# The attention's down projections as three fp16 products in place of fp32 ones

### Which function is being tuned?

```python
# _reference_tuple_inner, called with x = _layernorm(x after the first FFN)
h = (x - mu) * jax.lax.rsqrt(var + LN_EPS) * ln_scale + ln_bias   # 128 features
c_q = h @ w_down_q.T       # 64 latents
c_kv = h @ w_down_kv.T     # 64 latents
q = (c_q @ w_up_q.T) ...   # 16 heads of 64
k = (c_kv @ w_up_k.T) ...
v = (c_kv @ w_up_v.T) ...
```

### What was edited?

The down weights are loaded once, and split into an fp16 high and an fp16 low part by four small ACT copies and four small DVE subtractions in the last turn of the first FFN. In the block of the latents, DVE instead of ACT applies scale and bias from PSUM to h32; ACT copies h32 to fp16 (hh_hi); POOL subtracts to get the low part (hh_lo); and PE makes each product as three fp16 products added in PSUM. The norm chain's six operations ahead of a step are cut in two threes around the new DVE operation. Two small weight loads fall away.

```diff
-        wdn = sb("w_down_twice", [P, 2, 2, DH])
+        wd2 = sb("wd2", [P, 2, 3, P], F16)
...
-            for r in range(2):
-                act.dma_start(wdn[:, 0, r, :], wdq).then_inc(s_small, 16)
-                act.dma_start(wdn[:, 1, r, :], wdkv).then_inc(s_small, 16)
+            act.dma_start(st_dn[:, 0:64], wdq).then_inc(s_small, 16)
+            act.dma_start(st_dn[:, 64:128], wdkv).then_inc(s_small, 16)
...
+        def down_high(act, n):
+            k, r = n // 2, n % 2
+            nc.scalar.copy(wd2[:, k, 0, 64 * r:64 * r + 64], st_dn[:, 64 * k:64 * k + 64]).then_inc(s_dnh, 1)
+
+        def down_low(v, n):
+            k, r = n // 2, n % 2
+            v.wait_ge(s_dnh, n + 1)
+            nc.vector.tensor_tensor(wd2[:, k, 1, 64 * r:64 * r + 64], st_dn[:, 64 * k:64 * k + 64],
+                                    wd2[:, k, 0, 64 * r:64 * r + 64], ALU.subtract).then_inc(s_dnl, 1)
...
+                            elif first:
+                                if k in (4, 5, 6, 7):
+                                    down_high(act, k - 4)
...
                         if first and last:
+                            for k in range(4):
+                                after_[9 + k].append(lambda k=k: down_low(v, k))
...
                 for q in range(NQ + 1):
-                    some_norm(6)
+                    some_norm(3)
                     if q < NQ:
+                        v.wait_ge(s_yT, q + 1)
+                        if q >= 2:
+                            v.wait_ge(s_hlo, q - 1)
+                        nc.vector.tensor_scalar(h32[:, q % 2, :], ps[:, q % 2, :], lnsb[:, 0:1], lnsb[:, 1:2],
+                                                ALU.mult, ALU.add).then_inc(s_h32, 1)
+                        some_norm(3)
+
                         v.wait_ge(s_yn, q + 1)
...
+            @block.gpsimd
+            def _(pool):
+                for q in range(NQ):
+                    pool.wait_ge(s_h32, q + 1)
+                    pool.wait_ge(s_hhi, q + 1)
+                    if q >= 2:
+                        pool.wait_ge(s_lat, 3 * (q - 1))
+                    nc.gpsimd.tensor_tensor(hh_lo[:, q % 2, :], h32[:, q % 2, :], hh_hi[:, q % 2, :],
+                                            ALU.subtract).then_inc(s_hlo, 1)
...
-                    act.wait_ge(s_yT, q + 1)
+                    act.wait_ge(s_h32, q + 1)
...
-                    nc.scalar.activation(h32[:, q % 2, :], ps[:, q % 2, :], ACT.Identity, scale=lnsb[:, 0:1],
-                                         bias=lnsb[:, 1:2]).then_inc(s_h32, 1)
+                    nc.scalar.copy(hh_hi[:, q % 2, :], h32[:, q % 2, :]).then_inc(s_hhi, 1)
...
-                    pe.wait_ge(s_h32, q + 1)
+                    pe.wait_ge(s_hlo, q + 1)
...
                     for k in range(2):
-                        nc.tensor.matmul(ps[:, bank + k, :], wdn[:, k].rearrange("p r n -> p (r n)"), h32[:, q % 2, :],
-                                         start=True, stop=True).then_inc(s_lat, 1)
+                        for m, (w_, a_) in enumerate(((0, a_hi), (0, a_lo), (1, a_hi))):
+                            last = nc.tensor.matmul(ps[:, bank + k, :], wd2[:, k, w_, :], a_, start=(m == 0), stop=(m == 2))
+                        last.then_inc(s_lat, 1)
                     for j in range(4):
-                        last = nc.tensor.matmul(ps[:, bank + 2, DH * j:DH * j + DH], h32[:, q % 2, P * j:P * j + P], wdn[:, 1, 0, :],
-                                                start=(j == 0), stop=True, skip_group_check=True)
+                        cols = slice(P * j, P * j + P)
+                        for m, (a_, w_) in enumerate(((a_hi, 0), (a_hi, 1), (a_lo, 0))):
+                            last = nc.tensor.matmul(ps[:, bank + 2, DH * j:DH * j + DH], a_[:, cols], wd2[:, 1, w_, 0:DH],
+                                                    start=(j == 0 and m == 0), stop=(m == 2), skip_group_check=True)
```

More of the change, by code:

```diff
@@ L125, in build @@
         st_o = carve(PAIRS * D)
+        st_dn = carve(2 * P)
         st_r = carve(E)
@@ L133, in build @@
         s_wch, s_wcr = sem("wc_hi_done"), sem("wc_read")
-        s_uph, s_upl = sem("up_hi_done"), sem("up_lo_done")
+        s_uph, s_upl, s_dnh, s_dnl = sem("up_hi_done"), sem("up_lo_done"), sem("down_hi_done"), sem("down_lo_done")
         s_rt = sem("rtemp_done")
@@ L197, in latent_out_product @@
         def latent_out_product(pe):
-            pe.wait_ge(s_small, 144)
+            pe.wait_ge(s_small, 112)
             for hh in range(2):
@@ L747, in _ @@
                     if first:
-                        v.wait_ge(s_small, 144)
+                        v.wait_ge(s_small, 112)
                         nc.vector.reciprocal(rtemp[:], rtemp[:]).then_inc(s_rt, 1)
@@ L786, in build @@
         h32 = carve(2 * 512).rearrange("p (s n) -> p s n", s=2)
+        hh_hi = carve(2 * 512, F16).rearrange("p (s n) -> p s n", s=2)
+        hh_lo = carve(2 * 512, F16).rearrange("p (s n) -> p s n", s=2)
         assert area_at[0] <= 2 * 2 * S
         s_yr, s_yn, s_yT = sem("y_residual"), sem("yn_done"), sem("yT_done")
-        s_h32 = sem("h32_done")
+        s_h32, s_hhi, s_hlo = sem("h32_done"), sem("hT_hi"), sem("hT_lo")
         s_lat, s_lhi, s_llo = sem("latents_product"), sem("latents_hi"), sem("latents_lo")
@@ L868, in _ @@
                     bank = 2 + 3 * (q % 2)
-                    pe.wait_ge(s_h32, q + 1)
+                    pe.wait_ge(s_hlo, q + 1)
                     if q >= 2:
                         pe.wait_ge(s_llo, 3 * (q - 1))
+                    a_hi, a_lo = hh_hi[:, q % 2, :], hh_lo[:, q % 2, :]
                     for k in range(2):
-                        nc.tensor.matmul(ps[:, bank + k, :], wdn[:, k].rearrange("p r n -> p (r n)"), h32[:, q % 2, :],
-                                         start=True, stop=True).then_inc(s_lat, 1)
+                        for m, (w_, a_) in enumerate(((0, a_hi), (0, a_lo), (1, a_hi))):
+                            last = nc.tensor.matmul(ps[:, bank + k, :], wd2[:, k, w_, :], a_, start=(m == 0), stop=(m == 2))
+                        last.then_inc(s_lat, 1)
                     for j in range(4):
-                        last = nc.tensor.matmul(ps[:, bank + 2, DH * j:DH * j + DH], h32[:, q % 2, P * j:P * j + P], wdn[:, 1, 0, :],
-                                                start=(j == 0), stop=True, skip_group_check=True)
+                        cols = slice(P * j, P * j + P)
+                        for m, (a_, w_) in enumerate(((a_hi, 0), (a_hi, 1), (a_lo, 0))):
+                            last = nc.tensor.matmul(ps[:, bank + 2, DH * j:DH * j + DH], a_[:, cols], wd2[:, 1, w_, 0:DH],
+                                                    start=(j == 0 and m == 0), stop=(m == 2), skip_group_check=True)
                     last.then_inc(s_lat, 1)
```

### What does the profiler show before the change?

The page is one execution under the profiler, slowest core; times in us unless marked ns, Lnnn a source line. Parts: engine busy times, 40 slices in busy tenths (PEclk is TensorE's granted clock), DMA queues, the critical chain, the costliest instruction groups (busy, mean ns, idle before and its releaser), DMA issues. The chain is left out here.

```text
span 1777.4 us, 48752 instructions
## 1 busy us (share of the span) xinstructions
PE 1654.8 (93%) x19328; PEld 1064.8 (60%) x19328; DVE 1498.8 (84%) x3079; ACT 1238.5 (70%) x1743; POOL 1306.5 (74%) x914
## 2 busy tenths in 40 slices
PE   3999778999999999999999999999999999967999
PEld 2666533666666666666666666666666666644666
DVE  4888878999998999999999989999999999846763
ACT  3343354888888888888888888888888888863332
POOL 1555424888888888888888888888888888743545
PEclk9999887999999999999999999999999999997999
DMA  6333211111122211111111122111111112102334
GB/s 199 100 100 103 57 36 37 37 38 38 37 47 49 53 37 38 38 38 38 38 37 38 44 56 49 38 37 38 38 37 38 38 38 47 27 2 82 116 108 125
DMA packets 65633, 97.27 MB, mean 55 GB/s; under 512 B 11776, under 2 KB 24064, under 8 KB 65152
## 3 DMA queue, kind: packets, MB, share of 16 engines
q1 hardware_dynamic: 62320, 93.23, 20.1%
q10 hardware_dynamic: 3088, 0.92, 0.2%
HBM read 41.29 MB, written 2.36 MB: 25 GB/s over the span
## 5 line engine op out<-in xcount | busy, mean ns | idle before, releaser
L1176 POOL TENSOR_TENSOR area<-area 128x1024 f16<-128x1024 f32 (+1 forms) x512 | 833.1, 1645 | 159.7 <-ACT area L1144 137.4
L1070 DVE TENSOR_REDUCE area<-ps 128x1 f32<-128x512 f32 x1024 | 669.2, 686 | 60.1 <-PE ps L950 52.3
L1142 ACT ACTIVATE area<-ps 128x1024 f16<-128x1024 f32 x512 | 524.6, 1025 | 233.8 <-PE ps L977 232.9
L996 PE MATMUL ps<-cv_all,area 128*128 128x64 f16 x4096 | 458.7, 195 | 0.0
L994 PE MATMUL ps<-cv_all,area 128*128 128x65 f16 x4096 | 456.9, 193 | 1.5 <-POOL area L1176 1.5
L998 PE MATMUL ps<-cv_all,area 128*128 128x65 f16 x4096 | 455.3, 192 | 0.0
L996 PEld LDWEIGHTS ps<-cv_all,area 128*128 128x128 f16 x4096 | 381.3, 97 | 86.1
L994 PEld LDWEIGHTS ps<-cv_all,area 128*128 128x128 f16 x4096 | 384.1, 97 | 51.6 <-POOL area L1176 1.4
L976 PE MATMUL ps<-area 128*128 128x512 f16 x1024 | 390.2, 381 | 18.3 <-DVE area L1094 17.7
L950 PE MATMUL ps<-area 128*128 128x512 f16 x1024 | 395.0, 386 | 8.3 <-DMA area<-area 5.6
L977 PE MATMUL ps<-area 128*128 128x512 f16 x1024 | 389.0, 380 | 0.0
(11 more groups left out here) (157 smaller groups left out, 2416.1 us busy)
## 6 DMA issues: line engine op xcount, KB each, us to landing
area<-area SPq DMA_DIRECT2D x384, 128.0 KB, 2.4
area<-f_w_rows_in_dram SPq DMA_DIRECT2D x128, 256.0 KB, 3.3
xg<-in_x SPq DMA_DIRECT2D x4, 512.0 KB, 7.4
area<-in_wup SPq DMA_DIRECT2D x1, 2048.0 KB, 10.4
out_x<-xg SPq DMA_DIRECT2D x3, 512.0 KB, 4.5
cs<-in_rope SPq DMA_DIRECT2D x1, 1024.0 KB, 12.0
area<-area SPq DMA_DIRECT2D x64, 2.0 KB
area<-in_wo ACTq DMA_DIRECT2D x1, 512.0 KB, 6.9
```

Of the source, the lines that this page charges most:

```text
L996: nc.tensor.matmul(o[:, 0:DH], p_hi[:, s % 4, c:c + P], latents[:, DH + 1:CV], start=False, stop=False, skip_group_check=True)
L1070: nc.vector.tensor_reduce(mx[:, hd, kh, qt:qt + 1], bank, AX.X, ALU.max).then_inc(s_mr, 1)
L1142: nc.scalar.activation(p_hi[:, s % 4, :], sc, ACT.Exp, scale=0.125).then_inc(s_e16, 1)
L1176: nc.gpsimd.tensor_tensor(p_lo[:, s % 4, c0:], src[:, (s // 2) % 2, :], p_hi[:, s % 4, c0:], ALU.subtract).then_inc(s_pp, 1)
```

### How fast was the old version?

| what | value |
|---|---|
| time, median of 3 runs | 1781.48 us (1779.2 to 1781.82) |
| profiled execution, its own time | 1779.2 us |
| its span in the trace | 1777.4 us, mean granted TensorE clock 0.977 |
| busy in the span | PE 93%, DVE 84%, POOL 74%, ACT 70% |
| block of the latents | about 215 to 247 us of the span |

### What was expected?

No engine alone was taken to limit the block, but DVE's 28.6 us would become 34.2 in a block of 33. Terms 4 + 1 + 4.5 + 0.5 = 10 us gave 1791 us, range 1784 to 1797.

### Did it help?

The edit cost 0.62% of the run time.

| | before | changed |
|---|---|---|
| time, median | 1780.34 us (1777.53 to 1781.82, 6 runs) | 1790.97 us (1790.2 to 1792.49, 6 runs) |
| profiled execution, its span | 1779.2 us, 1777.4 us | 1791.68 us, 1789.9 us |
| block of the latents, from its first operation to the first product of the attention | 214.98 to 247.13: 32.2 us | 218.00 to 260.40: 42.4 us |
| the rest of the span | 1745.3 us | 1747.5 us |

The ratio of the times is 1.0062, with a 95% interval of 1.0049 to 1.0076: the change costs 10.6 us by the medians. The two profiled executions lie 12.5 us apart, and 10.3 of that are in the block of the latents.

The account below looks back on a forecast made before the run.

Parts of the forecast that it names:

- four terms: 4 us new DVE work, 1 us longer path, 4.5 us DVE waiting on POOL, 0.5 us weight splits; sum 10 us.
- The two large terms: In the block of the latents: 4 us from DVE's added operation and 4.5 us from DVE waiting while POOL subtracts.
- the smaller terms: 1 us once for the path from transposes to product, and 0.5 us for weight splits in the first FFN.
- The move of scale and bias to DVE: Block of the latents: 8 DVE operations of 695 ns add 5.6 us; the block grows by about 4 us.
- DVE stands still while POOL subtracts: Block of the latents: DVE's SBUF operations wait for POOL; half to all of 8 times 1 us lost, counted 4.5.
- The longer path from transposes to product: Block of the latents: an added copy and POOL subtraction take about 2 us once, of which 1 us is counted.
- Fp16 products in place of fp32 ones: PE in the block of the latents: somewhat shorter at most, and not what the block's end waits for.
- ACT's operation shorter by 1.5 us over the block: Block of the latents: 8 scale and bias operations of 796 ns become fp16 copies of about 608 ns.
- The split of the down weights in the first FFN: First FFN: the small splits of weights add 0.5 us.

### Why was the prediction right?

The prediction was 1791 us, a sum of 10 us made of four terms on 1781; measured were 1790.97 us against 1780.34 us, 10.6 us more. The main cause is that VectorE (DVE), one of three engines that were about equally busy in the block of the latents, got more work and was held up by GpSimd (POOL): its busy time in the block rose from 27.96 to 38.06 us, with 4.2 us idle before and 4.4 us after, and the block grew from 32.2 to 42.4 us. Of the 10.1 us of busy time 5.45 us came with the moved scale and bias and 4.65 us with POOL's subtractions. The two large terms were right in kind and nearly in size. That the whole sum came within 1 us is in part luck, as the smaller terms below were off both ways or can't be told from chance.

- **The move of scale and bias to DVE, predicted as 8 operations of 695 ns, 5.6 us, of which 4 us show.** Right. With this move alone, fp32 products kept and no POOL, the block took 36.8 us, 4.6 more, and the kernel 1785.12 us, 4.2 more than the 1780.95 us of the kernel before beside it. The operation was taken as long as a subtraction from PSUM; it took 805 ns, 6.4 us for eight. That did not show in full, since successive operations overlap at their ends: DVE's busy time rose by 5.45 us. The row by which DVE was called nearly full in the second half of the block, 11.26 of 12 us, is of its last 12 of 32 us; the sum doesn't use it.
- **DVE stands still while POOL subtracts, predicted as 4 to 8 us and counted as 4.5.** Right, and the term that decides between a slight and a clear loss. POOL's eight subtractions made in the same places, but into a tile that nobody reads, cost 3.7 us of block beside the same kernel without them (40.9 against 37.2 us), and the kernel took 1790.74 against 1785.49 us. In the changed kernel itself DVE's updates of the residual are 3.6 us busier than before (13.4 for 9.8) and one small norm operation 1 us. The term took half to all of eight steps to lose 1 us; five lose about 0.9 us each and three nothing. Why those three go free was not foreseen, and no run shows it.
- **The longer path from transposes to product, predicted as about 1 us once.** Small, as said, and only bounded. The changed kernel's block is 1.5 us longer than with POOL's subtractions made but not read; about 1 us of it is that DVE is held up in five steps of the changed kernel and in four of the other. That leaves about 0.5 us for the path, and the medians of the two kernels, 1790.97 and 1790.74 us, don't tell them apart. PE waits for POOL in seven steps of the changed kernel, 13.2 us in all, but DVE waits for what comes of PE's products only once, 0.6 us in the last step, and with PE's wait in place and the scale back on ACT the block is 37.0 us, so it isn't that wait which holds the steps.
- **Fp16 products in place of fp32 ones don't set the end, and with the fp16 copy were put at nothing.** Right but for a remainder. PE's busy time fell from 28.31 to 25.28 us in a block that grew. The copy and the split products, added to the moved operation without POOL's work, lengthened the block by 0.4 to 0.5 us, which the sum had nowhere.
- **ACT's operation shorter by 1.5 us over the block, left out of the sum.** Rightly left out: the operation is shorter by about as much as said (618 ns for 796), and nothing of it reaches the time, as ACT waits 12.6 us for DVE in the block.
- **The split of the down weights in the first FFN, predicted as 0.5 us.** Open. The block begins at 214.98 and 215.16 us in the two profiled kernels without the split, and at 215.36, 215.96, 216.31 and 218.00 us in the four with it. A cost between 0.4 and 1 us would fit the lower ones, but the changed kernel was already 1.3 us late at the fourth DVE product of the first FFN and 2.4 us late at the 14th, long before the split, so the chance in single profiles is larger than the term. The last turn of the first FFN, from one residual operation to the next around DVE's four small subtractions, took 21.07 and 21.28 us without the split and 21.52 to 21.94 us with it; the stretch ahead of it, with ACT's four copies, took 18.27 to 18.28 us in all six. That fits a cost of 0.2 to 0.9 us on DVE's side and none on ACT's, but one unchanged turn took between 20.48 and 21.90 us in the same six profiles, so it is not shown.

The granted TensorE clock fell in the block from 0.88 to 0.76 of full speed, a mix of the 2.4 and the 1.2 GHz level. At 239 us, after PE had waited 3.46 us for POOL, six products took 2.74 us at a granted clock of 0.50; at 233 us, after a wait of 3.15 us, six like ones took 1.47 us at 1.00, so the length of the wait alone does not tell which level follows. The lower clock cost nothing that shows, as DVE had no wait for PE in these steps: its idle time is in the first step, where it waits 2.1 us for the transposes, and at the last handover.

On the shared access the Trainium skill, in "SBUF — State Buffer", section "Who interferes with whom", says that VectorE and GpSimd share one pair of SBUF ports as an exclusive lock. The same section of the Trainium skill says that a VectorE operation with two SBUF inputs contends with a GpSimd operation that reads SBUF, one with at most one SBUF input outside the 2-port modes does not, and one in a 2-port mode, which a tensor_scalar can enter, contends, where whoever issues first gets the pair for the whole instruction and blocks the other. On the holding up the trace agrees: DVE's tensor_tensor from SBUF took 1.15 us beside POOL for 0.16 us alone, and its subtraction from PSUM, with one SBUF input, still took 0.69 us at 248.59 us beside POOL's operation of 248.21 us. On who goes first the recorded starts don't bear the rule out: at 232.06 and at 237.81 us a residual operation of DVE starts 0.05 us ahead of POOL's subtraction and still takes 1.29 us for 0.34.

### What carries over to other kernels?

Where three engines are about equally busy in a stretch, moving an operation from one to another can lengthen it by nearly the whole operation: look how much idle time the engine that gets it really has, apart from the waits that its dependences force on it, and price the move there (here 5.45 us more DVE work gave 4.6 us more block). Work given to an idle GpSimd isn't free when DVE works from SBUF beside it; price it by the trace's own pairs of POOL and DVE operations, and test it by letting GpSimd write where nobody reads. Leaving scale and bias on ScalarE saved 4.3 us of the 10.6 us; leaving GpSimd's subtraction out, and with it the low part of h from the result, saved 5.5 us.

### What did the runs show of the hardware?

The recorded starts don't tell who waits. In the changed kernel DVE's four residual operations begin at 242.82 and at 247.34 us, and POOL's subtraction 0.86 and 0.87 us later, the same within the rounding of the rows:

```profile
243.68 1.15 POOL L853 TENSOR_TENSOR area<-area 128x512 f16<-128x512 f32 x1 [4.67 <-ACT area L884]
248.21 1.25 POOL L853 TENSOR_TENSOR area<-area 128x512 f16<-128x512 f32 x1 [3.37 <-DVE area L825]
```

The first time the four took 2.10 us and POOL 1.15 us: DVE lost 1 us. The second time the four took 1.10 us and POOL 1.25 us: DVE lost nothing and POOL 0.1 us. Two steps that look alike in the trace so differ by 1 us for DVE. What decides it is not shown, and the cost of such a pairing should be given as a range.

A DVE tensor_scalar on 128x512 fp32 from PSUM with scale and bias read per partition took 805 ns, a tensor_tensor of the same 512 columns (on 64 partitions) from PSUM 694 ns; the extra 0.11 us had not been expected.
